# A two-layer adaLN transformer on 8 cores: transposes ahead of the scale product, held loads, GpSimd's gate weights behind its weight tiles

## The chip, the cores and the metric

One Trainium2 chip, 8 cores. Each core computes one element of a batch of 8 from its own copy of the weights; no core talks to another. The time is the device time of the slowest core in microseconds (us): 190.94 us, the median of three runs (190.9 to 191.09).

## The reference, cut to what matters

```python
x = L0_attn_x                                   # (8, 256, 256): one 256x256 slice per core
for layer in (0, 1):
    sa, ca, ga, sb, cb, gb = split(silu(c[layer]) @ wmod[layer], 6)       # shift, scale, gate
    ga, gb = [(2 * (g >= 0) - 1) * max(abs(g), 0.25) for g in (ga, gb)]
    h = layernorm(x) * (1 + ca) + sa
    x = x + ga * attention[layer](h)
    h = layernorm(x) * (1 + cb) + sb
    x = x + gb * feed_forward[layer](h)
# attention 0: 16 heads of 16, rotary on half of each head, softmax over 256 keys
# feed_forward 0: 16 experts of width 176, top 6 of a softmax router, silu(g) * u
# attention 1: differential attention, 16 heads, 4 key/value heads, causal:
#   (softmax(q1 k1) - lam * softmax(q2 k2)) v, group norm, then Wo
#   lam = exp(sum(lq1 * lk1)) - exp(sum(lq2 * lk2)) + 0.2
# feed_forward 1: silu(gate) * up of width 1024
```

## The kernel before, in words

Each core keeps its 256 tokens as two tiles of 128 partitions. Every engine has its own program, written out by hand: a list of instructions in a fixed order, with waits on semaphores between engines. TensorE, VectorE (DVE), ScalarE (ACT), GpSimd (POOL) and the queue of SyncE (SP) each work through their list in order; a waiting instruction holds up all that stands behind it on its engine.

The head. ScalarE's queue loads x and the first constants (L1668, L1669). SyncE's queue loads, in this order, the condition, the shift half and the scale half of the first modulation weights (L1590, L1591), the projection weights w_qkv in two pieces (L1593, L1594), the remaining 1 MB of wmod (L1595), wo (L1596), the rest of the constants (L1597), five small things, and then the weight tiles of the experts (`weights_load`, L751), four slots ahead. TensorE runs warm matmuls (`keep_clock`, L107: products of a zero tile that nobody reads), then the shift product, two warm matmuls, the scale product (`modulation_tensor`, L153), the transposes of the normalised x (`norm_tensor`, L265), and after two more warm matmuls the projections (L308). VectorE takes the shift and the scale out of PSUM (L163, L164); one half of h is made on ScalarE (L272), one on VectorE (L279). VectorE begins by clearing both halves of k_pad (L1777), so that a 64-row block of each half is zero, and only then takes the statistics of x.

Attention 0 (`attention0_tensor`). Per head: row scores for the maxima (L549), keyed scores (L583), exponentials on ScalarE (L670), values per group of four heads (L595). Per group VectorE copies the sums out (L707), ScalarE takes a logarithm (L674) and an exponential (L679), and VectorE scales the group (`scale_out`, L714). `project(g)` (L608) multiplies a scaled group by its block of wo and accumulates over the four groups. The gate of the attention is folded into wo: VectorE computes gate0a in four steps (`gate_vector`, the last at L206), GpSimd then multiplies each of wo's four blocks by it (`gate_weights`, L495). values(2) waits until group 0 is scaled, values(3) until groups 0 and 1 are.

GpSimd and the expert weights. Each weight tile (128x768) is split into a rounded part w_hi and a remainder w_lo. GpSimd splits the first six alone (`weights_hi`, L761, and `weights_lo`, L767); in the fourth round it first casts `which` (L1752, needed by scale_out(0)) and multiplies the gate into wo, so the fourth tile waits for gate0a. From the seventh tile on ScalarE makes w_hi (L759) and GpSimd w_lo. A slot of the raw weights is loaded again when its w_lo is done.

Norms. Two statistics (L236, L240), a logarithm and an exponential on ScalarE (L254, L257), and a subtract-and-scale per tile on VectorE (L245), then transposes, then h.

Layer 1. After the first norm TensorE projects (L308), VectorE finishes the gate, computes the negative lambda as one element per partition (L1815), rotates queries and keys (L343 to L349), ScalarE and GpSimd split them into high and low parts (L390, L392; L404, L407), TensorE turns them (L434). GpSimd works on the weight tile 26 in the same stretch (L767).

Of the kernel before, what the change touches and what calls it, by code (L numbers as in the profile page):

```python
# [21 lines left out]
F32 = mybir.dt.float32  # L22
# [3 lines left out]
ALU = mybir.AluOpType  # L26
# [77 lines left out]
def keep_clock(pe, c, bank, count):  # L104

    for _ in range(count):
        pe.matmul(c.ps[:, bank, :], c.warm[:, 0:P], c.warm[:, :], start=True, stop=True)  # L107
# [433 lines left out]
def attention0_tensor(pe, c, q, o, mo, next_mo):  # L541
# [86 lines left out]
    for h in range(HEADS):  # L628
        if h < LATE0:
            keys(h)  # L630
        if h in TURN_AT:
            turn_maxima(1 + TURN_AT.index(h))
        if h == LATE0 - 1:
            keys(h + 1)
        if LATE0 <= h + 1 and h + 2 < HEADS:
            keys(h + 2)
        if h + ROWS_AHEAD0 < HEADS:
            rows(h + ROWS_AHEAD0)
        if h in VALUES_AT:
            g, kt = divmod(VALUES_AT.index(h), BT)  # L640
            values(g, (kt,))
        if h in (2, 3):
            gate_tensor(pe, c, mo, h - 2, h - 1)
        if h == PROJECT_AT:
            project(0)

            pe.wait_ge(o.exp_done, HEADS - 3)
    keep_clock(pe, c, key0_bank(HEADS - 4), 3)
    values(GROUPS - 1)
    for g in range(1, GROUPS - 1):  # L650
        project(g)
    keep_clock(pe, c, key0_bank(HEADS - 4), 2)
    project(GROUPS - 1)


def attention0_scalar(a, c, o, next_mo):
# [419 lines left out]
MOMENTS0, AVERAGE0, SPREAD0, VARIANCE0, RSTD0 = 18, 19, 19, 20, 21  # L1076

LATE = 15
GATED_AFTER = (6, 9, 12, 15)


# [240 lines left out]
    rstd(2)  # L1322


def attention1_vector(v, c, o):
    ps = c.ps

    def max_of(r):
# [72 lines left out]
    for m in range(CHUNKS):  # L1401
        if m + ROWS_AHEAD1 < CHUNKS:
            max_of(m + ROWS_AHEAD1)
        n = set_at(m, SCALE_AFTER)
        if n is not None:
            scale_set(n)
        n = set_at(m, TAKE_AFTER)
        if n is not None and n % 2 == 1:
            take_group(n // 2)
        if m == MOMENTS0:  # L1410
            moments(0)
        if m == SPREAD0:
            spread(0)
# [47 lines left out]
def program(nc, args):  # L1461
    with ExitStack() as stack:
# [125 lines left out]
        def _(sp):  # L1588
            sp.dma_start(c.cond[:], args.cond).then_inc(cond_in, 16)
            sp.dma_start(c.wmod[:, :, 0:D], args.wmod[0][:, :, 0:D]).then_inc(mo0a.columns_in, 16)  # L1590
            sp.dma_start(c.wmod[:, :, D:2 * D], args.wmod[0][:, :, D:2 * D]).then_inc(mo0a.scale_in, 16)  # L1591
            w_qkv0 = args.w_attn[0][:, 0:KD * QKV].rearrange("p (k n) -> p k n", k=KD)
            sp.dma_start(c.w_qkv[:, :, 0:512], w_qkv0[:, :, 0:512]).then_inc(q0.w_in, 16)  # L1593
            sp.dma_start(c.w_qkv[:, :, 512:QKV], w_qkv0[:, :, 512:QKV]).then_inc(q0.wv_in, 16)  # L1594
            sp.dma_start(c.wmod[:, :, 2 * D:], args.wmod[0][:, :, 2 * D:]).then_inc(mo0b.columns_in, 16)  # L1595
            sp.dma_start(c.wo, args.w_attn[0][:, KD * QKV:]).then_inc(wo_in, 16)  # L1596
            sp.dma_start(c.consts[:, C_FIRST:], args.consts[:, C_FIRST:]).then_inc(rest_in, 16)  # L1597
# [26 lines left out]
        def _(pe):  # L1624
# [1 line left out]
            keep_clock(pe, c, 7, 14)  # L1626
            pe.wait_ge(cond_silu_done, 1)
            modulation_tensor(pe, c, mo0a, 0, KD)
            keep_clock(pe, c, 7, 2)
            modulation_tensor(pe, c, mo0a, KD, 2 * KD)  # L1630
            pe.wait_ge(consts_in, 16)
            norm_tensor(pe, c, norm0a)
            keep_clock(pe, c, 7, 2)
            qkv_tensor_project(pe, c, q0)
            qkv_tensor_turn(pe, c, q0, 0, 6)
            pe.wait_ge(pads_set, 2)
            pe.wait_ge(fills, FILLS)
            attention0_tensor(pe, c, q0, o0, mo0a, mo0b)

# [27 lines left out]
        def _(a):  # L1667
# [4 lines left out]
            a.preload_act_table_set("natural_log_exp_and_others")  # L1672
            a.wait_ge(eps_set, 1)
            norm_scalar_rstd(a, c, norm0a)
            norm_scalar(a, c, norm0a)
            for t in range(BT):
                qkv_scalar_plain(a, c, q0, t)
# [50 lines left out]
        def _(g):  # L1728
# [19 lines left out]
            for t in range(EARLY_SPLITS):  # L1748
                if t == 3:
                    g.wait_ge(c.which_cleared, 2)  # L1750
                    g.wait_ge(which_in, 16)
                    g.tensor_copy(c.which[0:2 * E, :], which_raw).then_inc(c.which_done, 1)  # L1752
                    g.wait_ge(wo_in, 16)
                    for f in range(GROUPS):
                        gate_weights(g, c, o0, f, mo0a)
                weights_hi(g, w, t, False)
                weights_lo(g, w, t)
            for t in range(EARLY_SPLITS, LATE_SPLITS):
                weights_lo(g, w, t)
            for tile in range(BT):  # L1760
# [11 lines left out]
        def _(v):  # L1772
            v.memset(c.warm[:], 0.0).then_inc(warm_set, 1)  # L1773
            v.memset(c.eps[:], EPS).then_inc(eps_set, 1)
            for half in range(2):
                other = slice(64 * (1 - half), 64 * (1 - half) + 64)
                v.memset(c.k_pad[half][other, :, :].bitcast(F32), 0.0).then_inc(pads_set, 1)  # L1777
            norm_vector(v, c, norm0a, lambda t: v.wait_ge(x_in, 16))
            modulation_vector(v, c, mo0a)
            norm_vector_h(v, c, norm0a)  # L1780
# [30 lines left out]
            norm_vector_h(v, c, norm1a)  # L1811
            for step in range(1, GATE_STEPS):
                gate_vector(v, c, mo1a, step)
            v.wait_ge(lam_step, 3)
            v.scalar_tensor_tensor(c.neg_lam[:], lam_exp[:, 1:2], -LAMBDA_INIT, lam_exp[:, 0:1], ALU.add, ALU.subtract)\  # L1815
                .then_inc(lam_step, 1)
            v.wait_ge(rest_in, 16)
            for t in range(BT):
                qkv_vector_rotate(v, c, q1, t)
            qkv_copies(v, c, q1, "dve", 0, len(q1.plan))  # L1820
            v.wait_ge(lam_step, 4)
            attention1_vector(v, c, o1)

            add_vector(v, c, o1, lambda t: c.ps[:, y1_bank(t), 0:D])
            norm_vector(v, c, norm1b, lambda t: v.wait_ge(o1.x_added, t + 1))
# [109 lines left out]
```

## Time and profile before

| | before |
|---|---|
| median of three runs | 190.94 us (190.9 to 191.09) |
| the profiled execution's own time | 191.0 us |
| its span on the slowest core (core 3) | 188.9 us |
| spans of cores 0 to 7 | 188.6, 187.9, 188.0, 188.9, 188.6, 187.7, 188.8, 187.8 us |
| TensorE busy on core 3 | 174.3 us (92%), granted clock 1.000 |
| VectorE, ScalarE, GpSimd busy | 120.7 (64%), 106.3 (56%), 93.5 us (49%) |
| chain that ended last, by engine | TensorE 71%, VectorE 9%, ScalarE 7%, DMA 5% |

The span runs from the first to the last instruction of a core; the time has the launch and the end around it. The chain follows back from the last instruction to what released each step. Times in the rows are microseconds from the span's start. A row of the timeline gives start, duration, engine, line, operation, tiles written and read, and in brackets the idle time before it and what ended that.

### The profile page before, as it was taken

To read this page: it belongs to the slowest core of one execution; us is meant where nothing else is said; L and a number is where in the kernel's file an instruction comes from. 1 tells how busy PE (TensorE), PEld (TensorE's weight loads), DVE (VectorE), ACT (ScalarE), POOL (GpSimd) and SP (SyncE) were. 2 spreads that over 40 slices of the span, in tenths; PEclk is the share of its full clock that TensorE was granted. 3 is DMA by queue.
4 is the path that set the end of the run, shared out by engine and by line. 5 is a ranking of instruction groups with operands and counts; after the bars stand their busy time and mean duration, and the time that the engine had idled before them with its cause. 6 is when DMAs were issued, how large, how long until landed. Compare 5 with 4: busy or idle time off the path is not lost.

```text
span 188.9 us, 3917 instructions; the slowest of 8 cores (187.7 to 188.9 us)
## 1 busy us (share of the span) xinstructions
PE 174.3 (92%) x1386; PEld 138.3 (73%) x1386; DVE 120.7 (64%) x308; ACT 106.3 (56%) x232; POOL 93.5 (49%) x97
## 2 busy tenths in 40 slices
PE   7798999899799999999999997798999888999992
PEld 2355896456499999999998786565665555789982
DVE  5528896743767666555555899798664566655543
ACT  4327968692358666666666318915666873254340
POOL 8821992079408888888884045492366740000000
PEclk9999999999999999999999999999999999999999
DMA  4799642002502699889998000000000000000001
GB/s 112 206 304 309 208 142 71 3 2 83 149 18 68 156 253 257 249 234 265 266 272 251 25 0 0 3 2 2 1 5 1 4 2 0 3 0 0 3 0 56
DMA packets 9458, 18.82 MB, mean 100 GB/s; under 512 B 1440, under 2 KB 4288, under 8 KB 9440
## 3 DMA queue, kind: packets, MB, share of 16 engines
q1 hardware_dynamic: 9152, 18.24, 34.3%
q10 hardware_dynamic: 288, 0.34, 0.5%
q8 instruction: 11, 0.18, 0.4%
q14 instruction: 7, 0.06, 0.1%
HBM read 18.28 MB, written 0.26 MB: 98 GB/s over the span
## 4 chain that ended last, share of the span: by engine, by line
PE 71%; DVE 9%; ACT 7%; DMA 5%; issue 4%; SPq 1%; POOL 1%; DVEq 0%; ACTq 0%; POOLq 0%
PE ps L827 21%; PE ps L868 10%; PE ps L1178 5%; DMA wmod<-in_wmod 4%; PE ps L107 3%; PE ps L153 3%; PE ps L595 2%; PE ps L1167 2%; PE ps L308 2%; PE ps L583 2%; PE ps L549 2%; PE ps L608 2%; PE ps L1128 2%; PE ps L1211 2%; PE ps L434 2%
## 5 line engine op out<-in xcount | busy, mean ns | idle before, releaser
L767 POOL TENSOR_TENSOR w_lo<-w_raw,w_hi 128x768 fp32r<-128x768 f32 x30 | 55.3, 1849 | 25.6 <-ACT w_hi L759 17.3
L827 PE MATMUL ps<-q_rows,w_hi 128*128 128x256 f32 x240 | 44.5, 284 | 0.0
L827 PEld LDWEIGHTS ps<-q_rows,w_hi 128*128 128x128 f32 x240 | 37.4, 192 | 0.4 <-issue 0.4
L827 PE MATMUL ps<-q_rows,w_lo 128*128 128x256 f32 x120 | 33.7, 283 | 0.0
L868 PE MATMUL ps<-w_hi,q_rows 128*128 128x256 f32 x120 | 26.2, 285 | 0.5 <-DVE q_rows L912 0.5
L759 ACT ACTIVATE w_hi<-w_raw 128x768 fp32r<-128x768 f32 x24 | 20.0, 844 | 9.3 <-PE ps L868 9.3
L827 PEld LDWEIGHTS ps<-q_rows,w_lo 128*128 128x128 f32 x120 | 23.0, 192 | 0.0
L868 PEld LDWEIGHTS ps<-w_hi,q_rows 128*128 128x128 f32 x120 | 20.7, 191 | 0.9 <-DVE q_rows L912 0.9
L904 DVE TENSOR_TENSOR ps<-probs,ps 128x256 f32<-128x256 f32 x22 | 9.4, 429 | 17.9 <-PE ps L857 17.8
L107 PE MATMUL ps<-warm 128*128 128x512 bf16 x58 | 18.6, 420 | 1.3 <-DVE warm L1773 1.3
L1438 POOL TENSOR_SCALAR_AFFINE_SELECT probs<-probs 128x256 f32<-128x256 f32 (+1 forms) x24 | 11.7, 490 | 13.5 <-ACT probs L1281 13.4
L880 ACT ACTIVATE probs<-ps 128x256 f32<-128x256 f32 x30 | 11.5, 384 | 11.7 <-PE ps L827 11.7
L899 DVE TENSOR_TENSOR probs<-probs,ps 128x256 f32<-128x256 f32 x30 | 12.6, 420 | 7.9 <-ACT probs L880 6.3
L1281 ACT ACTIVATE probs<-ps 128x512 f32<-128x512 f32 x24 | 13.7, 584 | 6.1 <-PE ps L1167 5.4
L868 PE MATMUL ps<-w_lo,q_rows 128*128 128x256 f32 x60 | 17.0, 283 | 0.0
L700 DVE TENSOR_REDUCE maxima<-ps 128x2 f32<-128x512 f32 x16 | 10.5, 689 | 2.3 <-PE ps L549 2.2
L1333 DVE TENSOR_REDUCE unit_maxima<-ps 128x2 f32<-128x512 f32 x16 | 10.4, 685 | 2.0 <-PE ps L1130 1.6
L868 PEld LDWEIGHTS ps<-w_lo,q_rows 128*128 128x128 f32 x60 | 11.5, 192 | 0.0
L308 PE MATMUL ps<-w_attn,h 128*128 128x256 f32 (+2 forms) x48 | 10.9, 383 | 0.3 <-ACT h L272 0.3
L670 ACT ACTIVATE probs<-ps 128x512 f32<-128x512 f32 x16 | 9.0, 593 | 3.3 <-PE ps L583 3.2
L107 PEld LDWEIGHTS ps<-warm 128*128 128x128 bf16 x58 | 6.1, 109 | 6.1 <-issue 2.5
L308 PEld LDWEIGHTS ps<-w_attn,h 128*128 128x128 f32 x48 | 7.9, 190 | 3.6 <-issue 1.9
(179 smaller groups left out, 353.1 us busy)
## 6 DMA issues: line engine op xcount, KB each, us to landing
w_raw<-in_w_tiles SPq DMA_DIRECT2D x30, 384.0 KB, 5.0
wmod<-in_wmod SPq DMA_DIRECT2D x8, 256.0 KB, 5.7
w_attn<-in_w_attn SPq DMA_DIRECT2D x4, 320.0 KB, 6.0
w_attn<-in_w_attn SPq DMA_DIRECT2D x2, 512.0 KB, 10.1
wmod<-in_wmod SPq DMA_DIRECT2D x1, 1024.0 KB, 11.0
x_tokens<-in_x ACTq DMA_DIRECT2D x1, 256.0 KB, 3.4
w_attn<-in_w_attn SPq DMA_DIRECT2D x1, 256.0 KB, 8.4
q_rows<-max_rows SPq DMA_DIRECT2D x16, 2.0 KB
```

The costliest lines, as they stand in the source:

```text
L107: pe.matmul(c.ps[:, bank, :], c.warm[:, 0:P], c.warm[:, :], start=True, stop=True)
L308: mm = pe.matmul(c.ps[:, bank, at:at + hi - lo], c.h[:, k, t * P:(t + 1) * P], c.w_qkv[:, k, lo:hi], start=(k == 0), stop=(k == KD - 1))
L700: v.tensor_reduce(c.maxima[h // PER_GROUP][:, :, h:h + 1], ps[:, row0_bank(h), :].rearrange("p (q k) -> p q k", q=BT), AX.X, ALU.max).then ...
L759: eng.activation(w.hi[t % W_SLOTS][:], w.raw[:, t % RAW_SLOTS, :], ACT.Copy).then_inc(w.hi_done, 1)
L767: g.tensor_tensor(w.lo[t % W_SLOTS][:], w.raw[:, t % RAW_SLOTS, :], w.hi[t % W_SLOTS][:].bitcast(F32), ALU.subtract)\
L827: mm = pe.matmul(c.ps[:, up_bank(n), part * T:(part + 1) * T], a[:, at:at + P], b[:, k, :], start=(first and e == 0), stop=(last and e == ...
L868: mm = pe.matmul(c.ps[:, y_bank(t), 0:D], a[:, n % 2, t * P:(t + 1) * P], b[:, 2 * KD * P:], start=(n == m.first and e == 0), stop=(n == m ...
L880: a.activation(c.silu[:, n % 2, :], c.ps[:, up_bank(n), 0:T], ACT.Silu).then_inc(m.sems.silu_done, 1)
L899: v.tensor_tensor(c.act[:, n % 2, :], c.silu[:, n % 2, :], c.ps[:, up_bank(n), T:2 * T], ALU.mult)\
L1281: a.activation(c.probs[:, m % PROB_SLOTS, :], ps[:, key_bank(m), :], ACT.Exp, scale=SCALE).then_inc(o.exp_done, 1)
L1333: v.tensor_reduce(o.maxima[p][:, 1, i:4:2], by_half(bank), AX.X, ALU.max).then_inc(o.max_done, 1)
L1438: g_.affine_select(out=at, in_=at, compare_op=ALU.is_ge, fill=0.0, base=0, pattern=[[0, count], [1, P]], channel_multiplier=-1).then_inc(o ...
```

## The change

On SyncE, w_qkv is issued only when x has landed, and the rest of wmod with all that follows only when the scale half has landed. On TensorE, the transposes of the first norm move ahead of the scale product, with three warm matmuls behind it in place of two twice. One half of k_pad is cleared by four ScalarE copies of the zero tile in place of a VectorE memset. At the end of attention 0 the wait for the thirteenth exponential and both groups of warm matmuls go. GpSimd multiplies the gate into wo after its first six weight tiles, not in the middle of them. In layer 1 the negative lambda moves from ahead of the rotations into the loop of attention 1, at its sixth chunk.

```diff
             gate_tensor(pe, c, mo, h - 2, h - 1)
         if h == PROJECT_AT:
             project(0)
-
-            pe.wait_ge(o.exp_done, HEADS - 3)
-    keep_clock(pe, c, key0_bank(HEADS - 4), 3)
     values(GROUPS - 1)
-    for g in range(1, GROUPS - 1):
+    for g in range(1, GROUPS):
         project(g)
-    keep_clock(pe, c, key0_bank(HEADS - 4), 2)
-    project(GROUPS - 1)
...
+LAMBDA_AT = 5
...
-def attention1_vector(v, c, o):
+def attention1_vector(v, c, o, negate_lambda):
...
             max_of(m + ROWS_AHEAD1)
+        if m == LAMBDA_AT:
+            negate_lambda()
...
             sp.dma_start(c.wmod[:, :, D:2 * D], args.wmod[0][:, :, D:2 * D]).then_inc(mo0a.scale_in, 16)
+            sp.wait_ge(x_in, 16)
             w_qkv0 = args.w_attn[0][:, 0:KD * QKV].rearrange("p (k n) -> p k n", k=KD)
             sp.dma_start(c.w_qkv[:, :, 0:512], w_qkv0[:, :, 0:512]).then_inc(q0.w_in, 16)
             sp.dma_start(c.w_qkv[:, :, 512:QKV], w_qkv0[:, :, 512:QKV]).then_inc(q0.wv_in, 16)
+            sp.wait_ge(mo0a.scale_in, 16)
             sp.dma_start(c.wmod[:, :, 2 * D:], args.wmod[0][:, :, 2 * D:]).then_inc(mo0b.columns_in, 16)
...
             modulation_tensor(pe, c, mo0a, 0, KD)
-            keep_clock(pe, c, 7, 2)
-            modulation_tensor(pe, c, mo0a, KD, 2 * KD)
             pe.wait_ge(consts_in, 16)
             norm_tensor(pe, c, norm0a)
-            keep_clock(pe, c, 7, 2)
+            modulation_tensor(pe, c, mo0a, KD, 2 * KD)
+            keep_clock(pe, c, 7, 3)
...
-            pe.wait_ge(pads_set, 2)
+            pe.wait_ge(pads_set, 5)
...
             norm_scalar_rstd(a, c, norm0a)
+            a.wait_ge(warm_set, 1)
+            for piece in range(4):
+                a.activation(c.k_pad[1][0:64, 2 * piece:2 * piece + 2, :],
+                             c.warm[0:64, :].rearrange("p (j n) -> p j n", j=2), ACT.Copy).then_inc(pads_set, 1)
             norm_scalar(a, c, norm0a)
...
                     g.tensor_copy(c.which[0:2 * E, :], which_raw).then_inc(c.which_done, 1)
-                    g.wait_ge(wo_in, 16)
-                    for f in range(GROUPS):
-                        gate_weights(g, c, o0, f, mo0a)
                 weights_hi(g, w, t, False)
                 weights_lo(g, w, t)
+            g.wait_ge(wo_in, 16)
+            for f in range(GROUPS):
+                gate_weights(g, c, o0, f, mo0a)
...
-            for half in range(2):
-                other = slice(64 * (1 - half), 64 * (1 - half) + 64)
-                v.memset(c.k_pad[half][other, :, :].bitcast(F32), 0.0).then_inc(pads_set, 1)
+            v.memset(c.k_pad[0][64:P, :, :].bitcast(F32), 0.0).then_inc(pads_set, 1)
...
-            v.wait_ge(lam_step, 3)
-            v.scalar_tensor_tensor(c.neg_lam[:], lam_exp[:, 1:2], -LAMBDA_INIT, lam_exp[:, 0:1], ALU.add, ALU.subtract)\
-                .then_inc(lam_step, 1)
             v.wait_ge(rest_in, 16)
...
-            v.wait_ge(lam_step, 4)
-            attention1_vector(v, c, o1)
+            def negate_lambda():
+                v.wait_ge(lam_step, 3)
+                v.scalar_tensor_tensor(c.neg_lam[:], lam_exp[:, 1:2], -LAMBDA_INIT, lam_exp[:, 0:1], ALU.add,
+                                       ALU.subtract).then_inc(lam_step, 1)
+                v.wait_ge(lam_step, 4)
+
+            attention1_vector(v, c, o1, negate_lambda)
```

## Rows read from the trace of the kernel before

**Rows 1.** Chain of waits of core 3, first 50 us: start, duration, what.
```profile
1.99 7.16 DMA wmod<-in_wmod
...
10.37 0.46 PE ps L265 x4
...
41.08 1.06 PE ps L608 x4
42.14 0.65 PE ps L107 x3
42.79 1.00 PE ps L595 x16
43.79 1.93 PE ps L608 x8
45.71 0.43 PE ps L107 x2
```

**Rows 2.** Timeline of core 3, the head.
```profile
3.76 0.55 SPq L1595 DMA_DIRECT2D wmod<-in_wmod  x1
...
7.11 0.73 DVE L245 TENSOR_SCALAR ln_xn<-x_tokens,ln_moments,ln_rstd 128x256 f32<-128x256 f32 x2 [0.46 <-ACT ln_rstd L257]
...
10.48 0.15 DVE L164 TENSOR_SCALAR scale0a<-ps 128x2 f32<-128x2 f32 x1
...
10.91 0.56 ACT L272 ACTIVATE h<-ps,shift0a,scale0a 128x256 f32<-128x256 f32 x1 [3.69 <-PE ps L265]
...
11.57 5.40 PE L308 MATMUL ps<-w_attn,h 128*128 128x512 f32 x16 [0.33 <-ACT h L272]
```

**Rows 3.** Timeline of core 3, the end of attention 0.
```profile
38.19 0.42 DVE L206 SCALAR_TENSOR_TENSOR gate0a<-gate_sign,gate_size 128x256 f32<-128x256 f32 x1
...
38.53 0.42 DVE L714 TENSOR_TENSOR o<-ps,roped 128x256 f32<-128x256 f32 x1
...
39.44 0.64 PE L595 MATMUL ps<-probs,values 128*32 128x256 f32 x8
...
40.86 1.08 ACT L670 ACTIVATE probs<-ps 128x512 f32<-128x512 f32 x2
...
45.23 0.42 DVE L714 TENSOR_TENSOR o<-ps,roped 128x256 f32<-128x256 f32 x1 [0.93 <-ACT roped L679]
```

**Rows 4.** DMA issues of core 3 within 0 to 12 us: count, KB, median to landing.
```profile
w_raw<-in_w_tiles SPq DMA_DIRECT2D x4, 384.0 KB, 11.0
```

**Rows 5.** Busy time by stretch, core 3: engines, then PEclk, DMA share, GB/s.
```profile
12.00:16.00 4.00, 4.00 (x13) 2.14 (x12) 1.54 (x5) 1.10 (x3) 0.00 (x0) 1.00 0.99 323
```

**Rows 6.** Timeline of core 3, GpSimd.
```profile
18.90 0.83 POOL L761 CAST w_hi<-w_raw 128x768 fp32r<-128x768 f32 x1 [0.76 <-DMA w_raw<-in_w_tiles]
...
26.92 2.52 POOL L1752 CAST which<-o 32x2816 fp32r<-32x2816 uint8 x1
38.76 2.81 POOL L495 TENSOR_TENSOR w_attn<-w_attn,gate0a 128x256 f32<-128x256 f32 x4 [9.32 <-DVE gate0a L206]
```

**Rows 7.** Timeline of core 3, layer 1 between norm and attention.
```profile
108.73 5.47 PE L308 MATMUL ps<-w_attn,h 128*128 128x128 f32 x32
...
109.49 2.05 POOL L767 TENSOR_TENSOR w_lo<-w_raw,w_hi 128x768 fp32r<-128x768 f32 x1 [7.79 <-DVE h L279]
109.79 1.77 DVE L1815 SCALAR_TENSOR_TENSOR neg_lam<-lam_exp 128x1 f32<-128x1 f32 x1
...
114.84 0.65 PE L434 MATMUL ps<-consts_t,k_stack 128*128 128x128 f32 x4 [0.64 <-POOL k_stack L404]
```

**Rows 8.** Timeline of core 4, first weight tile and end of the gate.
```profile
20.00 0.83 POOL L761 CAST w_hi<-w_raw 128x768 fp32r<-128x768 f32 x1 [1.68 <-DMA w_raw<-in_w_tiles]
...
38.00 0.42 DVE L206 SCALAR_TENSOR_TENSOR gate0a<-gate_sign,gate_size 128x256 f32<-128x256 f32 x1
```

**Rows 9.** Timeline of core 3, the second norm of layer 0.
```profile
47.74 1.80 POOL L767 TENSOR_TENSOR w_lo<-w_raw,w_hi 128x768 fp32r<-128x768 f32 x1
...
48.91 1.10 DVE L245 TENSOR_SCALAR ln_xn<-x_tokens,ln_moments,ln_rstd 128x256 f32<-128x256 f32 x2 [0.46 <-ACT ln_rstd L257]
```

## The prediction

> **What bounds the kernel now.** I read the page first (TensorE is busy 92% of the span and its lines lead the chain), then the spans of all cores, then the chain of waits of the first 50 us, then the timelines of each engine around the five places that the diff touches. Two things are to be seen. First, the chain of the head runs through a transfer: the scale half of wmod is issued at 1.99 and lands 7.16 us later, then come the scale product, the transposes (ending about 10.83), h and the projections [rows 1]. Second, the end of a core follows its head: the projections start at 11.57 on core 3, the slowest (span 188.9 us), and spans differ by about what the heads differ. So a microsecond off a stage on this chain counts as a microsecond, as long as no other engine becomes late.
>
> **Head.** Today the transposes stand behind the scale product. At 10.37 the product is done and four transposes take 0.46 us; VectorE's copy of the scale is done at 10.48 + 0.15 = 10.63, and ScalarE starts h at 10.91 [rows 1, 2]. The input of the transposes is ready at 7.11 + 0.73 = 7.84 [rows 2], so ahead of the scale product they fit into TensorE's wait for the transfer. Then h waits for the copy alone: 10.63 plus 0.05 of semaphore, 10.68, a gain of 0.23. Bounds: 0 and 0.46, the transposes' whole time. The three warm matmuls that replace two end before h does, as h takes over 0.5 us.
>
> The pad: one VectorE memset becomes four ScalarE copies of 64x512. The nearest row is two 128x512 activations in 1.08 us [rows 3], so 2.2 us in all. They lie in the 3.69 us in which ScalarE waits for the transposes [rows 2], cost nothing there, and would hold h back only if the scale landed more than a microsecond sooner than today.
>
> The held loads: w_qkv now waits for x, and the 1 MB rest of wmod and all behind it wait for the scale to land. The scale's landing could gain from less traffic; the price is a later start of the rest: issued at 3.76 today [rows 2], after 1.99 + 7.16 = 9.15 with the change, 5.39 us later. What hides this: the DMA engines are at a share of 0.99 from 12 to 16 us [rows 5], and the first weight tiles take 11.0 us to land [rows 4], mostly behind other bytes. I take 0 for the scale's gain. Bounds: 0.3 later, and 0.9 sooner, where the ScalarE copies and the landing of w_qkv would stop it; today w_qkv never ends TensorE's wait, h does [rows 2].
>
> The Trainium skill, "DMA: Bandwidth & Descriptors", section "Queues, rings and completion order", says that each DMA engine takes one queue's descriptors in ring order; by that, loads queued behind the scale on SyncE's own queue can't delay it on the same engine, and the hold gains 0; without it the sum would be up to 0.9 better.
>
> For the weight tiles I take 0.4 us later (bounds 0, as the queue is full anyway, and 5.39, as if nothing were caught up).
>
> **GpSimd's order and what it collides with.** GpSimd starts tile 0 at 18.90 when its load lands, has three tiles done when the cast of "which" begins at 26.92 (8.02 us), and the cast takes 2.52; today it then waits for gate0a until 38.76 [rows 6]. With gate_weights moved behind, tiles 3 to 5 run at once, and the last w_lo ends 8.02 + 2.52 + 8.02 = 18.56 us after the start: at 37.46 today's start, 37.86 with 0.4 more. This is just ahead of gate0a, whose last VectorE step (L206) starts at 38.19 on core 3 [rows 3].
>
> L206 reads two SBUF tiles, as w_lo does. The case has such a pair: L1815, one element per partition, took 1.77 us and ended at 111.56, beside a w_lo that ended at 109.49 + 2.05 = 111.54 [rows 7]. So L206 would stand still until w_lo ends. Core 3: L206 at 37.96, w_lo done at 37.86: free. Core 4 starts tile 0 at 20.00 and L206 at 38.00 [rows 8]; w_lo ends at 20.00 + 18.56 + 0.4 = 38.96, so L206 is 0.96 late. Its slack: scale_out(0) ends at 38.53 + 0.42 = 38.95 and values(2), which needs it, starts at 39.44 [rows 3]: 0.49. Core 4 loses 0.47 here, in place of its 0.23 of the head. Bounds: 0 and, with the tiles another microsecond late, 1.5. project(0), at 41.08 [rows 1], still finds its gated weights: four multiplies took 2.81 us [rows 6], 0.7 for the first, done by about 40.2 on core 4.
>
> The Trainium skill, "SBUF — State Buffer", section "Who interferes with whom", says that a VectorE instruction with two SBUF inputs contends with a GpSimd instruction that reads SBUF, through a shared port. The trace agrees (1.77 us for one element). If the rule did not reach L206, core 4 would lose nothing and the time would be that of the rival "no lock" below.
>
> **The end of attention 0.** After project(0), 41.08 to 42.14, stand three warm matmuls, 0.65 us, and after project(1) and (2) two more, 0.43 us; both lie on the chain [rows 1]. ScalarE's last exponentials end at 40.86 + 1.08 = 41.94 [rows 3], so without the first three, values(3) starts at 42.14 in place of 42.79, and project(1) at 43.14. What is late next before project(3): scale_out(3) ends at 45.23 + 0.42 = 45.65 today [rows 3]; it hangs on values(3), so 45.00. project(2) would end at 45.07. So project(3) moves from 46.14 to 45.07: 0.65 + 0.43 = 1.08. Bounds: 0.65 (if ScalarE's logarithm and exponential of the last group bind) and 1.08. The granted clock of core 3 is full (1.00, 2.4 GHz) in the stretch of rows 5 as in the page's row of all slices; no gap of TensorE arises where the warm matmuls stood, so I cost their loss at nothing [rows 5].
>
> **The norm behind it.** Two subtract-and-scale steps (L245) take 0.73 us in the head [rows 2] but 1.10 in the second norm, where a w_lo runs from 47.74 to 49.54 [rows 9]. That tile is done before 40 with the change. Gain 1.10 - 0.73 = 0.37, as transposes and h hang on it; bounds 0 and 0.37.
>
> **Layer 1.** L1815 moves into the attention loop, where VectorE idles on TensorE. In place of 111.56 the rotations start when the first projection is there: TensorE projects from 108.73 for 5.47 us [rows 7]; a quarter of the columns, 1.4 us, are needed: 110.15, 1.4 us sooner. But TensorE can't turn the keys before its own projections end at 114.20; it turns them at 114.84 today [rows 7]. What survives is 114.84 - 114.20 = 0.64. Bounds 0 and 1.4.
>
> **Sum.** 1.08 + 0.37 + 0.64 = 2.09 on every core. Core 3: 188.9 - 0.23 - 2.09 = 186.6. Core 4: 188.6 + 0.47 - 2.09 = 187.0, now the slowest. The profiled execution took 191.0, 2.1 more than its span: 189.1. The median of the three runs, 190.94, is 0.06 below that execution, which changes nothing at this precision. Forecast 189.1.
>
> **Rivals.** *The hold pays*: the scale lands 0.9 sooner on the slowest cores and the tiles come no later. Core 3 then gains 1.13 in the head, but L206 at 37.06 waits for w_lo until 37.46, within its slack: 186.6 - 0.9 = 185.7. Core 4's w_lo ends at 38.56, L206 is 0.56 late, 0.07 beyond its slack: 188.6 + 0.07 - 2.09 = 186.6, 188.7 in time. For it: 7.16 us is long for the third transfer of its queue [rows 1], and larger ones are issued before it lands [rows 2]. Against: those stand behind it in the same queue. *No lock*: L206 isn't held; core 3 is slowest again, 186.6 + 2.1 = 188.7. Against it stands L1815. *Half is lost*: GpSimd's tiles land 1.4 us late, core 4 loses 1.47, or the end of attention 0 gives only 0.65 and layer 1 nothing: 189.1 + 1.0 = 190.1. *The change doesn't shorten the chain*: only the head's 0.23 is left, 190.7. For it: every gain but the head's is next to another engine's work; against: the warm matmuls are visibly on the chain.
>
> *Slower: the tiles come late.* If transfers take as long after their issue as today, the 5.39 us of later issue reach tile 0: start at 20.00 + 5.39 = 25.39 on core 4, last w_lo at 43.95, L206 5.95 late, 5.46 beyond its slack: 188.6 + 5.46 - 2.09 + 2.1 = 194.1. It decides from a delay where core 4 reaches 188.9: 188.6 - 2.09 + d + 0.07 = 188.9, d = 2.3 us. Against it: the 11.0 us of the first tiles are a queue's, not a fixed time, since the DMA engines are full while they wait [rows 4, 5].
>
> **How the numbers follow.** Forecast 0.53; the hold pays or no lock 0.20 (188.7); half is lost 0.15 (190.1); the chain not shortened 0.06 (190.7); slower 0.06. About 0.2% (0.38 us) can be told from no change. Faster by more than that: 0.53 + 0.20 + 0.15 = 0.88; within it 0.06; slower 0.06. Range: with the best bounds of head and layer 1 together 188.7 falls to 188.0; on the other side it takes in the half-lost case, 190.2.
>
> **What the profile after would show.** Head: transposes before the second group of L153, h about 0.3 after that group. Tail: project(0), values(3), project(1) without L107 between, project(3) some 1.1 sooner relative to project(0). L206 next to w_lo: 0.42 if free, more if held. L245 of the second norm near 0.73 for two. L343 of layer 1 starting near 1.5 us after the projections. The forecast is wrong if GpSimd's first tile starts over 2 us later, if the granted clock drops in attention 0, or if a core's head gets longer through w_qkv.

## The result, and the profile after

The changed kernel takes 189.44 us (median of 13 runs, 188.67 to 191.49) against 190.96 for the kernel before (13 runs, 190.79 to 193.96), a ratio of 0.9928 with a 95% interval of 0.9903 to 0.9953. That is about 1.4 us faster by the ratio; forecast were 1.9 (189.1, range 188.0 to 190.2). The time lies in the range, but several terms of the sum don't stand, and errors of both signs nearly cancel. In some runs two cores or a whole die have a lower granted clock than the rest (0.81 for 15 us or more in the traces of e1, g1 and g2): the ratios below leave out the runs that this made much longer, and the mean spans also leave out those cores in the runs that stay, two runs each of g1 and g2 among them.

| profiled execution | before | after |
|---|---|---|
| time, span of the slowest core | 191.0, 188.9 (core 3) | 189.87, 187.9 (core 7) |
| spans of the other cores | 187.7 to 188.8 | 185.9 to 187.1 |
| projections start, latest of 8 cores | 11.57 (core 3) | 11.20 (core 1) |
| GpSimd's first tile starts, 8 cores | 18.51 to 20.00 | 19.29 to 22.65 |
| second norm's two scale steps (L245) | 1.08 to 1.11 | 0.73 to 0.74 |

Some lines moved: L709 after is L714 before, L756 and L762 are L761 and L767, and L1124 is L1128. The TensorE timeline of core 7, the slowest one after, shows the head, the end of attention 0 and layer 1.

```profile
7.33 1.08 PE L153 MATMUL ps<-cond_silu,wmod 128*128 128x64 f32 x8
8.25 0.61 PE L265 MATMUL ps<-consts_t,ln_xn 128*128 128x128 f32 x4
8.69 1.00 PE L153 MATMUL ps<-cond_silu,wmod 128*128 128x64 f32 x8
9.53 0.81 PE L107 MATMUL ps<-warm 128*128 128x512 bf16 x3
10.64 1.53 PE L308 MATMUL ps<-w_attn,h 128*128 128x512 f32 x3 [0.30 <-ACT h L272]
...
42.20 1.10 PE L608 MATMUL ps<-w_attn,o 128*128 128x256 f32 x4 [1.25 <-DVE o L709]
43.23 1.07 PE L595 MATMUL ps<-probs,values 128*32 128x256 f32 x16
44.23 3.13 PE L608 MATMUL ps<-w_attn,o 128*128 128x256 f32 x12
...
108.69 5.47 PE L308 MATMUL ps<-w_attn,h 128*128 128x128 f32 x32
114.01 0.60 PE L434 MATMUL ps<-consts_t,k_stack 128*128 128x128 f32 x4
...
120.52 0.47 PE L1124 MATMUL ps<-k_pad,q_rows 128*128 128x512 f32 x1 [0.87 <-DVE q_rows L454]
```

The head has the new order: transposes, then the scale product, with no idle time for the transfer between them. The end of attention 0 is shorter as well: values(3) directly behind project(0), the twelve multiplies of the other projects in a row. But project(0) stood idle for 1.25 us, which no row of before shows [rows 1]. The idle time is put down to group scaling by VectorE; that instruction (L709) is timed at 40.81 + 0.43 = 41.24, almost a microsecond earlier, so the last wait was another one. GpSimd's timeline of the same core has it.

```profile
22.65 0.83 POOL L756 CAST w_hi<-w_raw 128x768 fp32r<-128x768 f32 x1 [2.66 <-DMA w_raw<-in_w_tiles]
...
39.59 1.83 POOL L762 TENSOR_TENSOR w_lo<-w_raw,w_hi 128x768 fp32r<-128x768 f32 x1
41.38 2.78 POOL L495 TENSOR_TENSOR w_attn<-w_attn,gate0a 128x256 f32<-128x256 f32 x4
```

The first tile starts at 22.65, 2.65 behind the latest of before [rows 8]. The sixth w_lo ends at 41.4, the gate's multiplies follow without a gap, and project(0) starts at 42.20, when the first multiply is through (41.38 + 0.7). So the multiplies waited for GpSimd's own tiles, no longer for the gate as in [rows 6].

VectorE's timeline of core 7 has the gate's last step, held by a w_lo (36.72 + 1.83 = 38.55) as L1815 was in [rows 7], the second norm at 0.73 as in the head, and in layer 1 the rotations starting 1.67 behind the projections (2.75 before: 111.48 - 108.73).

```profile
37.24 1.59 DVE L206 SCALAR_TENSOR_TENSOR gate0a<-gate_sign,gate_size 128x256 f32<-128x256 f32 x1
...
46.96 0.85 DVE L474 TENSOR_TENSOR x_tokens<-x_tokens,ps 128x256 f32<-128x256 f32 x2 [0.79 <-PE ps L608]
...
49.26 0.73 DVE L245 TENSOR_SCALAR ln_xn<-x_tokens,ln_moments,ln_rstd 128x256 f32<-128x256 f32 x2 [0.46 <-ACT ln_rstd L257]
...
110.36 0.56 DVE L343 TENSOR_TENSOR probs<-ps,consts_t 128x384 f32<-128x384 f32 x1 [0.52 <-PE ps L308]
```

Why the tiles come late is on SyncE's queue and in the transfers (core 7; the columns of the second view are those of [rows 5]).

```profile
8.12 0.56 SPq L1595 DMA_DIRECT2D wmod<-in_wmod  x1
...
9.82 2.06 SPq L1598 DMA_DIRECT2D lam_in<-in_lam  x1
...
13.75 2.45 SPq L746 DMA_DIRECT2D w_raw<-in_w_tiles  x4
```

```profile
8.00:10.00 2.00, 2.00 (x19) 1.73 (x18) 0.23 (x3) 0.02 (x2) 1.92 (x2) 1.00 0.61 216
10.00:12.00 2.00, 1.70 (x5) 0.68 (x4) 0.94 (x3) 0.56 (x1) 0.00 (x0) 1.00 0.63 49
12.00:16.00 4.00, 4.00 (x14) 2.28 (x12) 2.44 (x9) 2.04 (x5) 0.00 (x0) 1.00 0.99 280
```

The same stretch of core 7 before:

```profile
10.00:12.00 2.00, 1.67 (x5) 0.82 (x5) 0.94 (x3) 0.40 (x1) 0.60 (x2) 1.00 0.96 295
```

The rest of wmod is issued at 8.12 (3.77 on this core before) and the weight tiles from 13.75 (8.32 before). From 12 us on the DMA engines are as full as they were; ahead of that there is a hole, 49 GB/s in place of 295, which isn't made up. The prediction looked at 12 to 16 us only [rows 5]. Not every core shows the hole: from 10 to 12 us cores 1, 2, 4 and 7 move 37 to 127 GB/s, cores 0, 3, 5 and 6 251 to 326 (all cores before: 288 to 335). On these four the first tile is still 2.6, 0.4, 1.6 and 1.9 us later than before, so the hole is a part of the cause and not the whole.

The loss and the gains of this execution can be closed: from the slowest core before (core 3) to the slowest after (core 7) the start of the projections falls by 11.57 - 10.64 = 0.93; from there to h of the second norm it takes 50.59 - 10.64 = 39.95 in place of 50.61 - 11.57 = 39.04, 0.91 more (project(0) is 2.13 late, 0.84 of it comes back at x_added, the instruction that adds the attention to x, and 0.37 in the norm); the stretch of layer 1 gives 0.96 back (row scores 120.52 - 108.69 = 11.83 behind the projections, 121.52 - 108.73 = 12.79 before). The sum, -0.98, is the difference of the spans, 1.0.

### The profile page after: what moved, and what is told of

It is laid out like the page before. It is cut to its first block, busy times and chain, and to the rows that moved or that the text cites. A ratio compares the mean times of both kernels' runs of the same rounds, so it can differ in the third digit from the quotient of the medians.

```text
span 187.9 us, 3908 instructions; the slowest of 8 cores (185.9 to 187.9 us)
## 1 busy us (share of the span) xinstructions
PE 173.8 (93%) x1380; PEld 137.9 (73%) x1380; DVE 118.4 (63%) x307; ACT 108.4 (58%) x236; POOL 93.5 (50%) x97
## 4 chain that ended last, share of the span: by engine, by line
PE 73%; DVE 10%; ACT 8%; issue 5%; DMA 1%; POOL 1%; SPq 0%; DVEq 0%; ACTq 0%; POOLq 0%
PE ps L822 22%; PE ps L863 10%; PE ps L107 7%; PE ps L1174 5%; PE ps L153 4%; PE ps L308 3%; PE ps L608 2%; PE ps L1163 2%; PE ps L549 2%; PE ps L1124 2%; PE ps L1207 2%; PE ps L434 2%; PE ps L852 1%; PE ps L265 1%; PE ps L595 1%
## 5 line engine op out<-in xcount | busy, mean ns | idle before, releaser
L762 POOL TENSOR_TENSOR w_lo<-w_raw,w_hi 128x768 fp32r<-128x768 f32 x30 | 55.3, 1849 | 31.0 <-ACT w_hi L754 22.8
L107 PE MATMUL ps<-warm 128*128 128x512 bf16 x52 | 17.7, 446 | 1.3 <-DVE warm L1776 1.3
```

What stands on the lines that cost most here:

```text
L762: g.tensor_tensor(w.lo[t % W_SLOTS][:], w.raw[:, t % RAW_SLOTS, :], w.hi[t % W_SLOTS][:].bitcast(F32), ALU.subtract)\
```

## The experiments

Two lengths are used below, both counted from the start of the projections of layer 0 on the same core. S is the start of GpSimd's first tile. D is the delay of project(0): its start less 29.43, which is what lies between on the cores of before (41.01 - 11.57 = 29.44 on core 3). x_added is L474.

The theory: the hold of the rest of wmod makes GpSimd's tiles late, and the late tiles reach project(0) in two ways: first L206 is held by the last w_lo, and with still later tiles the gate's multiplies stand behind it. The rivals: the lock alone; the end of attention 0 gives nothing; the holds pay in the head more than they cost.

| kernel | median us | ratio to before, 95% interval |
|---|---|---|
| changed kernel, first time | 189.44 | 0.9928 (0.9903 to 0.9953) |
| f1, changed kernel again | 189.39 | 0.9910 (0.9888 to 0.9932) |
| e1, without the second hold | 188.07 to 188.55 (4 runs) | 0.9881 (0.9859 to 0.9903) |
| e2, no holds | 188.48 | 0.9892 (0.9863 to 0.9922) |
| e3, gate after five tiles | 188.15 | 0.9867 (0.9850 to 0.9883) |
| e4, before with the tail alone | 193.10 | 1.0131 (1.0105 to 1.0158) |
| f2, no holds, gate after five | 188.37 | 0.9857 (0.9836 to 0.9878) |
| f3, before with lambda alone | 190.31 | 0.9952 (0.9934 to 0.9970) |
| f4, before with tail and order | 190.00 | 0.9938 (0.9921 to 0.9955) |
| g1, as f2, transposes behind | 188.70 to 189.29 (4 runs) | 0.9893 (0.9875 to 0.9911) |
| g2, f2 again | 189.22 | 0.9896 (0.9871 to 0.9921) |
| g3, e3 again | 188.43 | 0.9857 (0.9837 to 0.9876) |
| g4, second hold alone, gate after five | 188.47 | 0.9866 (0.9850 to 0.9883) |

Kernels of one letter ran on the same chip beside the same runs of before (medians 190.89, 191.22 and 191.02).

**e1 and e2: the holds.** From the changed kernel, e1 drops the second of these waits, e2 both.

```diff
             sp.dma_start(c.wmod[:, :, D:2 * D], ...).then_inc(mo0a.scale_in, 16)
-            sp.wait_ge(x_in, 16)
...
-            sp.wait_ge(mo0a.scale_in, 16)
```

> The changed kernel without the wait for the scale half: only w_qkv is still held, for x. Theory (the second hold costs): in the changed kernel it brings the weight tiles 0.4 to 3.8 us later, so the gate's four multiplies, now behind six tiles, come late and project(0) waits up to 1.25 us for them. Without it GpSimd's first tile starts at 18.5 to 20.5 on every core, project(0) has no idle time ahead of it beyond 0.2, and the time falls by about 1.0 where the scale lands no later, 188.4; with the scale half a microsecond later, 188.9. Rival A (the hold pays in the head more than it costs): 189.9 or more. Rival B (the lock of the last gate step decides, not the tiles): the tiles start sooner, project(0) still waits about 1 us, time as with both holds, 189.4.

> The changed kernel with neither wait on the queue of SyncE. Theory: w_qkv's hold gave the scale half what it gained in landing (about 1 us on the slow cores), so here the scale lands again 7 us after its issue on some cores, h waits for it (start near 10.7 on these), and the time is 0.3 to 0.5 above the kernel with the first hold alone. Rival A (only the 1 MB rest disturbs the scale): same scale landing as with the first hold alone is not possible, both lose the sooner landing, and the two times are equal. Rival B (holds do nothing for the head): scale lands as in the changed kernel, time 188.4 here and with the first hold alone.

Measured: without the second hold the first tile starts at 18.7 to 20.1 (e1, cores 0 to 5) and at 18.1 to 19.4 (e2), as before, and the time falls by 0.3 to 0.9 us by the ratios (e1 and e2 against the two of the changed kernel; some of the intervals overlap). That the hold of the rest makes the tiles late is shown. But project(0) is not free in e1. On core 3, VectorE and TensorE:

```profile
37.18 1.83 DVE L206 SCALAR_TENSOR_TENSOR gate0a<-gate_sign,gate_size 128x256 f32<-128x256 f32 x1
38.93 0.41 DVE L709 TENSOR_TENSOR o<-ps,roped 128x256 f32<-128x256 f32 x1
```

```profile
10.58 1.96 PE L308 MATMUL ps<-w_attn,h 128*128 128x512 f32 x4 [1.03 <-DMA w_attn<-in_w_attn]
...
39.49 0.64 PE L595 MATMUL ps<-probs,values 128*32 128x256 f32 x8 [0.98 <-DVE o L709]
```

L206 takes 1.83 in place of 0.42, since the last w_lo runs from 36.91 to 38.73; scale_out(0) and values(2) are late behind it. S is 9.56 here and D 41.07 - 10.58 - 29.43 = 1.06. So the lock decides in e1 and, on most cores of the changed kernel, the queue of the multiplies: rival B is half right. The first row of TensorE shows a price of the first hold: the projections wait for w_qkv, on 7 of 8 cores of e1, and start at 10.65 in the mean, at 10.20 in e2. So the expected loss of e2 against e1 did not come; over all undisturbed cores the mean span is 185.96 in e1 and 185.94 in e2, with a standard error of 0.06 and 0.05.

**e3: the gate's multiplies ahead of the sixth tile,** both holds kept.

```diff
             for t in range(EARLY_SPLITS):
...
+                if t == EARLY_SPLITS - 1:
+                    g.wait_ge(wo_in, 16)
+                    for f in range(GROUPS):
+                        gate_weights(g, c, o0, f, mo0a)
                 weights_hi(g, w, t, False)
                 weights_lo(g, w, t)
-            g.wait_ge(wo_in, 16)
-            for f in range(GROUPS):
-                gate_weights(g, c, o0, f, mo0a)
```

> The changed kernel, both holds kept, with GpSimd's four gate multiplies ahead of its sixth tile in place of behind it. Theory (project(0) waits for gated weights that stand behind late tiles): the multiplies come 2.7 us sooner in the queue, so project(0) starts without a wait and the time falls by 0.8 to 1.1, to 188.3 to 188.6; the norm behind attention 0 stays near 0.73 to 1.1 for its two scale steps. Rival B (the lock of the last gate step): the gate itself is what is late, project(0) waits as before: 189.4. Rival C (the end of attention 0 gives nothing even with project(0) on time): project(0) earlier, x_added not, 189.4.

Measured: 188.15. GpSimd's and TensorE's rows of core 1, whose projections start at 9.89, so that S is 20.91 - 9.89 = 11.02, more than on ten of the sixteen cores measured in the changed kernel:

```profile
20.91 0.83 POOL L756 CAST w_hi<-w_raw 128x768 fp32r<-128x768 f32 x1 [2.16 <-DMA w_raw<-in_w_tiles]
...
37.23 2.81 POOL L495 TENSOR_TENSOR w_attn<-w_attn,gate0a 128x256 f32<-128x256 f32 x4 [0.42 <-DVE gate0a L206]
```

```profile
39.32 1.13 PE L608 MATMUL ps<-w_attn,o 128*128 128x256 f32 x4
```

The multiplies follow the gate again, and D is 39.32 - 9.89 - 29.43 = 0.00 with tiles as late as that. So up to this S the lateness costs only through what stands behind the sixth tile. Rivals B and C fall. The lock is not gone, though: L206 can still meet the fifth w_lo, and with later tiles it does. In g4, which has the same order on GpSimd, S is 12.26 on core 5, the fifth w_lo runs until 36.80 + 1.83 = 38.63, and D is 1.08:

```profile
36.80 1.83 POOL L762 TENSOR_TENSOR w_lo<-w_raw,w_hi 128x768 fp32r<-128x768 f32 x1
```

```profile
37.06 1.84 DVE L206 SCALAR_TENSOR_TENSOR gate0a<-gate_sign,gate_size 128x256 f32<-128x256 f32 x1
```

**f1: the changed kernel again, with the delay computed from S.**

> The changed kernel itself, on the chip and beside the runs on which the next three are measured. Theory from the runs so far: with S the start of GpSimd's first tile counted from the start of the projections, project(0) stands 29.43 us behind the projections as long as S is under 8.48; above it L206 waits for the last w_lo (delay S - 8.48) until it slips in ahead of that tile (S over 9.9), and then the gate's multiplies stand behind the tile (delay S - 9.88). So each core's delay can be computed from S, within 0.15. Time 189.0 to 189.7. Rival (the delay has another cause, such as the number of transfers in flight): the delays do not follow this curve.

Measured 189.39. D as measured and as computed, and L206's duration:

| kernel, core | S | D | computed | L206 |
|---|---|---|---|---|
| e2, core 7 | 8.43 | -0.01 | 0 | 0.68 |
| e2, core 2 | 8.92 | 0.39 | 0.44 | 1.18 |
| e1, core 4 | 9.22 | 0.70 | 0.74 | 1.49 |
| e1, core 3 | 9.56 | 1.06 | 1.08 | 1.83 |
| f1, core 5 | 9.84 | 0.08 | 1.36 | 0.42 |
| after, core 1 | 9.98 | 0.09 | 0.10 | 0.42 |
| f1, core 0 | 10.52 | 0.51 | 0.64 | 0.86 |
| after, core 7 | 12.01 | 2.13 | 2.13 | 1.59 |
| f1, core 4 | 12.10 | 2.24 | 2.22 | 1.70 |

The delay is a saw: it rises with the lock until L206 slips in between two tiles, falls to nothing, and rises again with the queue. The other eleven cores of the two executions of the changed kernel, cores 0 to 5 of e1 and all cores of e2 agree within 0.15; f1's core 5 shows that the tooth ends a little lower, by 9.84. Its position is that of the prediction: w_lo ends S + 18.56 after the projections, L206 needs its place at 26.6 to 27.0.

**f2, g2, g3, g4: what the holds are worth when the gate's multiplies don't wait for the sixth tile.** All have the gate after five tiles: f2 and g2 without holds, g3 with both, g4 with the second alone.

> The changed kernel with neither hold, and the gate's multiplies ahead of GpSimd's sixth tile. Theory (the holds give the head nothing, and both ways of freeing project(0) work on the same microsecond): S about 8.4, project(0) at 29.43 behind the projections on every core, x_added 4.80 later; time 188.0 to 188.3, the same as with the holds and the early gate (188.15). Rival (the holds give the head 0.3 or more): projections start that much later than with both holds, time 188.5. Rival (the two gains add): 187.3.

> Neither hold, gate's multiplies after five tiles, again, as the companion of the other three. Expected 188.4, as in the call before.

> Both holds, gate's multiplies after five tiles, again. Theory (the holds give the head under 0.2): within 0.2 of the kernel with neither hold. Rival (the holds land the scale sooner, as S no longer matters here): 0.3 or more below it, 188.1 or less. Prediction's step: 0.

> The second hold alone (the 1 MB rest waits for the scale), w_qkv issued at once, gate's multiplies after five tiles. Theory (holds give nothing): within 0.2 of neither hold. Rival (the first hold is what makes w_qkv end the wait of the projections on some cores, and the rest is what disturbs the scale): w_qkv never ends the wait, projections start 0.3 sooner than with both, 187.9 or less.

Measured: f2's ratio, 0.9857, is that of e3 (0.9867) within the intervals, so freeing project(0) in two ways gives no more than in one. Over all undisturbed cores the mean span is 185.97 and 186.07 in f2 and g2, 185.91 in g3, 186.02 in g4, with a standard error of 0.06 to 0.09. What the holds give is at most about 0.2 and can't be told from nothing. In the traces they do act. The scale product starts more than 1.45 behind the shift product on 30 of 72 cores in the nine profiled executions in which w_qkv isn't held (before, e2, e4, f2, f3, f4, g1, g2, g4), and on 3 of 40 in the five in which it is (after, e1, e3, f1, g3); on 26 of these 33 TensorE sat idle until the scale had landed. From the span's start the scale lands at 8.28 in the mean and at 9.24 at the latest without the hold, at 7.66 and 8.41 with it. Every core held its loads in the same runs, so it stays open whether the core's own w_qkv is what delays the scale or the loads of the other cores. It is the first hold that does this: none of 8 in e1, 4 of 8 in g4. But w_qkv ends the wait of the projections in 12 of those 40, in 2 of the 72, and h starts no earlier on the core where it is latest: at 10.36 in the mean of the four executions with both holds, at 10.33 in that of e2, f2, g2 and g4. On that core of each of the four with both holds it is the shift half that TensorE waits for: it lands at 7.21 to 7.77, the shift product starts 0.13 behind it, and the scale has been there for 0.75 us or more when its product starts.

**f3: lambda alone.** From the kernel before, only L1815 moves.

> The kernel before with one part of the change: the negative lambda moved into the loop of attention 1. Theory of the prediction: the keys can't be turned before TensorE's own projections end, 0.64 gained: 190.3. Rival (the turn of the keys was held by the last rotation and split, which all start 1.1 to 1.4 sooner; the rows behind keep 0.95, as the changed kernel's trace shows): 189.95. Rival (something behind takes it back): 190.9.

Measured 190.31 against 191.22, 0.91 gained. TensorE of core 0:

```profile
108.35 5.48 PE L308 MATMUL ps<-w_attn,h 128*128 128x128 f32 x32
113.66 0.60 PE L434 MATMUL ps<-consts_t,k_stack 128*128 128x128 f32 x4
...
120.18 0.47 PE L1129 MATMUL ps<-k_pad,q_rows 128*128 128x512 f32 x1 [0.87 <-DVE q_rows L454]
```

The first keys are turned 5.31 behind the start of the projections (6.11 in [rows 7]), the row scores (L1129, L1128 before) start at 11.83 (12.79). So the keys do wait for the projections, as predicted, but 0.80 comes off there in place of 0.64, and 0.96 in all at the row scores.

**e4 and f4: the end of attention 0, alone and with GpSimd's order.** From the kernel before, e4 takes the wait and the warm matmuls out of `attention0_tensor`; f4 also moves the gate's multiplies behind six tiles.

```diff
-            pe.wait_ge(o.exp_done, HEADS - 3)
-    keep_clock(pe, c, key0_bank(HEADS - 4), 3)
     values(GROUPS - 1)
-    for g in range(1, GROUPS - 1):
+    for g in range(1, GROUPS):
         project(g)
-    keep_clock(pe, c, key0_bank(HEADS - 4), 2)
-    project(GROUPS - 1)
```

> The kernel before with one part of the change: no wait for the thirteenth exponential and no warm matmuls at the end of attention 0. Theory: all 1.08 us come off, as GpSimd's gate multiplies are on time here: 189.9. Rival (the exponentials of the last group bind): 0.65, 190.3. Rival C (something behind takes it back): 190.9.

> The kernel before with two parts of the change: the end of attention 0 without its warm matmuls, and GpSimd's gate multiplies behind six tiles. Theory (the two need each other: alone, the shorter end moves the second norm onto the w_lo, its two scale steps took 1.91 in place of 1.10, and on some cores the clock fell to half behind it): the scale steps take 0.73, the granted clock stays at 1.00 in 50 to 57, and 0.80 + 0.37 comes off where S is under 8.48: 189.7; with S up to 8.6 on some cores the lock takes 0.1 back. Rival (the clock falls because the warm matmuls are gone, whatever the norm takes): clock 0.50 on some cores again, 192 or more.

Measured: e4 is 2.2 us slower than before, f4 1.2 faster. The shorter end works in both: x_added stands 45.67 - 40.87 = 4.80 behind project(0) in e4, 5.60 before (46.61 - 41.01). In e4 it brings the second norm onto a w_lo. Core 7 of e4, VectorE, GpSimd, TensorE and the stretches (columns as in [rows 5]):

```profile
47.97 1.90 DVE L245 TENSOR_SCALAR ln_xn<-x_tokens,ln_moments,ln_rstd 128x256 f32<-128x256 f32 x2 [0.46 <-ACT ln_rstd L257]
```

```profile
47.60 1.80 POOL L762 TENSOR_TENSOR w_lo<-w_raw,w_hi 128x768 fp32r<-128x768 f32 x1
```

```profile
49.61 0.76 PE L265 MATMUL ps<-consts_t,ln_xn 128*128 128x128 f32 x4 [1.82 <-DVE ln_xn L245]
```

```profile
48.00:50.00 2.00, 0.39 (x3) 0.27 (x4) 1.87 (x2) 0.08 (x1) 1.40 (x1) 1.00 0.65 194
50.00:52.00 2.00, 2.00 (x11) 1.39 (x11) 1.45 (x4) 0.98 (x2) 0.00 (x0) 0.69 0.56 167
52.00:56.00 4.00, 4.00 (x20) 4.00 (x20) 2.37 (x17) 1.66 (x3) 0.00 (x0) 0.50 0.04 15
```

The two scale steps take 1.90 in place of 1.10, which is the 0.80 that the end had given: on core 1 h of the second norm starts 49.74 - 10.71 = 39.03 behind the projections, before 49.61 - 10.53 = 39.08. TensorE's wait for the norm (ahead of L265) grows from 1.00 to 1.03 us before to 1.80 to 1.83, and it comes back at half its clock (0.50, 1.2 GHz) on cores 3, 6 and 7. Their spans are 190.6 to 191.4, those of the other five 188.0 to 188.7, so the clock costs some 2.7 us; in each of the six runs of e4 it fell on two to four cores, not always the same. All eight cores have the long norm and the same wait, so what picks those that fall is open. Core 1 of f4, the same stretches and L245:

```profile
48.00:50.00 2.00, 1.44 (x8) 0.76 (x8) 1.28 (x3) 0.77 (x3) 0.00 (x0) 1.00 0.00 0
...
52.00:56.00 4.00, 3.82 (x33) 3.61 (x32) 2.58 (x17) 2.83 (x5) 0.00 (x0) 1.00 0.00 0
```

```profile
48.10 0.74 DVE L245 TENSOR_SCALAR ln_xn<-x_tokens,ln_moments,ln_rstd 128x256 f32<-128x256 f32 x2 [0.46 <-ACT ln_rstd L257]
```

With no tile beside the norm it takes 0.74, TensorE's wait is 0.65 on every core, its clock stays full on all, and both gains arrive: 0.80 + 0.37 expected, 191.22 - 190.00 = 1.22 measured. The rival that the missing warm matmuls alone bring the clock down falls.

**g1: the transposes behind the scale product,** else as f2 and g2.

> As the kernel with neither hold and the gate after five tiles, but with the transposes back behind the scale product, as before. Prediction's step: the transposes ahead are worth 0.23 (bounds 0 to 0.46), so this is 0.23 above its companion of this call, about 188.6. Rival (from the traces so far: projections start at 10.9 to 11.1 in the mean with the transposes behind, 10.2 to 10.6 with them ahead): 0.5 above. Rival (the shift product and the transposes are themselves what TensorE is late with): the same time.

Measured: the mean span of the undisturbed cores is 186.16 (standard error 0.10) against 186.07 (0.06) in g2, and the times overlap, so 0.23 can't be told from nothing there. In the traces it is plain. From the scale product to h it takes 1.54 to 1.62 us on every core of g1, 1.30 to 1.38 on every core of g2. Core 0 of g1 and core 4 of g2, TensorE:

```profile
8.41 1.00 PE L153 MATMUL ps<-cond_silu,wmod 128*128 128x64 f32 x8
9.25 0.61 PE L265 MATMUL ps<-consts_t,ln_xn 128*128 128x128 f32 x4
...
10.61 0.67 PE L308 MATMUL ps<-w_attn,h 128*128 128x512 f32 x1 [0.33 <-ACT h L272]
```

```profile
8.68 1.00 PE L153 MATMUL ps<-cond_silu,wmod 128*128 128x64 f32 x8
9.52 0.81 PE L107 MATMUL ps<-warm 128*128 128x512 bf16 x3
10.62 0.67 PE L308 MATMUL ps<-w_attn,h 128*128 128x512 f32 x1 [0.30 <-ACT h L272]
```

From product to projections 2.20 and 1.94.

## Why the prediction was right or wrong, step by step

Direction and range held. The forecast came within 0.35 of the time partly because terms of both signs were mis-sized: the late tiles cost about 1 us (0.8 to 1.4 by the ratios of e3 and g3 against the two of the changed kernel) where 0.47 was foreseen on one core, layer 1 gave 0.3 more, the end of attention 0 gave 0.3 less. That these came out so near is luck. One of the prediction's own signs of being wrong, a first tile over 2 us later, did appear.

- *Transposes, 0.23.* Right in the traces: 0.24 from the scale product to h (g1, g2). The four ScalarE copies cost nothing in the changed kernel: they end by 8.78 on every core, and h starts 0.03 to 0.04 behind VectorE's copy of the scale, at 9.51 or later. What their counterpart gives, statistics of x that start sooner on VectorE, was not tried alone.
- *The hold gains 0 for the head.* Right in the time (within about 0.2: f2, g2, g3, g4), wrong in how. The Trainium skill, "DMA: Bandwidth & Descriptors", section "Queues, rings and completion order", was read in the prediction as meaning that loads queued behind the scale on the same queue can't delay it. The traces don't bear that out: with w_qkv issued at once the scale is late on 30 of 72 cores, with w_qkv held on 3 of 40, though the loads of the other cores, held in the same runs, are a rival cause. What that gains is not seen in the latest start of h, where the shift half is waited for, and w_qkv, which never ended the wait before, now does in 12 of 40: the limit that the prediction named for its upper bound.
- *Tiles 0.4 later.* This is the step that failed, as a size. Over the eight cores the first tile came 2.16 later in the mean (19.13 to 21.29), and up to 3.84 on one core. Against the slower rival the prediction had argued that the 11.0 us of the first tiles are a queue's, as the DMA engines are full in 12 to 16 us. They are full there after, too. But an issue held by 4.4 us left the engines part idle ahead of that stretch on four of the eight cores, and on core 7 a small load issued between took 2.06 us to issue in place of 0.62. That the hold of the rest is what makes the tiles late is shown by e1; how it does so on the four cores without a hole is open. The slower rival had the right mechanism and the wrong end: it let the whole 5.39 arrive.
- *The lock on L206, 0.47 on core 4.* Right: S of 8.60 + 0.4 = 9.0 falls on the tooth of the saw, where 8.92 cost 0.39 and 9.22 cost 0.70. The Trainium skill's rule in "SBUF — State Buffer", section "Who interferes with whom", is borne out by L206, which took up to 1.84 beside a w_lo and 0.42 without. The rival "no lock" falls.
- *project(0) still finds its gated weights.* Wrong, and only because of the step before: with S over 9.9 the multiplies stand behind the sixth tile. The prediction placed them by the gate (L206), not by GpSimd's own list in which they had just been moved behind six tiles.
- *The end of attention 0, 1.08.* Measured 0.80 at x_added (e4, f4). The first three warm matmuls gave their 0.65. Of the second pair 0.43 was counted and 0.15 came. project(3) starts 45.98 - 41.01 = 4.97 behind project(0) before and 45.06 - 41.00 = 4.06 on core 1 of f4, 0.91 less: it still needs scale_out(3), which ends at 45.00 there, so part of the pair had only filled a wait. The prediction had the new place right (45.07), but took the old one from the chain's 46.14, where the timeline has 45.98. The add behind it moved by 0.80 only; why 0.11 less than project(3) is open.
- *No cost for the clock.* Right for the whole change, for a reason the prediction lacked. Taken alone (e4), the same edit cost 2.2 us, because it moved the norm's gap onto a GpSimd tile. GpSimd's order is what makes the edit safe.
- *The norm, 0.37.* Right: 1.10 to 0.73, on all cores.
- *Layer 1, 0.64.* Too small: 0.91 in time (f3), 0.96 at the row scores. The bound named, the end of TensorE's own projections, is the right one for the first keys. But its end, 114.20, is a modelled one, and the keys start 5.32 behind the projections' start, not 5.47: 0.79. Behind it the second tile gains more: its rotation (L349) took 1.31 before, from 115.73, with GpSimd's split running until 116.29, and 0.88 after.

What stays open, besides, is the head. Subtracting f3 and f4 (0.9 and 1.2) from what e3, f2 and g3 gain (2.6 to 2.9), 0.5 to 0.7 is left for it, of which the transposes explain 0.24. One profile of each kernel, whose heads differ by half a microsecond from execution to execution, doesn't settle the rest; over all of them the shift half alone lands anywhere from 5.2 to 7.9 us.

A better version than either has e3's order, the gate's multiplies after five tiles: 0.9867 and, again, 0.9857 of the time before (g3), where the changed kernel has 0.9928 and 0.9910. It needs neither hold, and is safer without the second: D is 0.01 at an S of 11.22 (g3), 0.32 at 11.54 and 1.08 at 12.26 (g4), while S is at most 9.94 in f2, g1 and g2.

## What to carry to other kernels

When an instruction is moved behind others in a queue, compute when those others end, and again with their inputs as late as the rest of the change could make them; a delay that is harmless now may be what the moved instruction waits for. Look for the hole that a held transfer leaves ahead of a full stretch, not only at the full stretch. And an edit that shortens one engine's path moves all that follows against the other engines: the same edit was worth 0.8 us with its companion and cost 2.2 without.

## What the runs showed of the hardware that was not expected

- A scale step of 128x256 on VectorE has one tensor input from SBUF; two of them took 0.73 us alone and 1.90 beside a GpSimd w_lo (e4).
- TensorE's granted clock fell to 0.50 behind a wait of 1.80 to 1.83 us, on some cores of a program and not on others with the same wait, and cost 2.7 us (e4); behind waits of 1.00 to 1.03 (before) and 0.65 (f4) it stayed full on every core.
- A transfer landed later when more loads were issued right behind it: the scale with w_qkv issued at once or held (8.28 against 7.66 in the mean, 30 of 72 cores late against 3 of 40). The loads of all cores changed together, so the queue itself is not shown to be the cause.
- Issuing a 32 KB load took 2.06 us on SyncE in one core of the changed kernel, 0.62 on the same core before.
